# The last step of an iterated inverse, applied to a 16-column block as two products

**Profile.** One profiled execution on the slowest core, in us unless ns is written; L12 is line 12 of the kernel. 1 busy time (PEld: TensorE's weight loads), 2 busy tenths in 40 slices (PEclk: granted clock), 3 DMA queues, 4 the chain that ended last, 5 costly groups with the idle time before them and its releaser, 6 DMA issues. The chain is left out here.

```text
span 505.0 us, 16211 instructions
## 1 busy us (share of the span) xinstructions
PE 460.2 (91%) x7384; PEld 357.5 (71%) x7410; DVE 209.0 (41%) x490; ACT 172.2 (34%) x360; POOL 45.9 (9%) x57
## 2 busy tenths in 40 slices
PE   6298998999998999996999999999998998898987
PEld 2298665777876777875687877788885566676766
DVE  2667366244443334443226353132236651515342
ACT  1035740325530326530227441344424214242320
POOL 1211021002010002010002010000011020202020
PEclk9699999999999989999899999999999999989999
DMA  8930000000000000000000000000000000000001
GB/s 183 252 35 1 1 1 1 3 1 5 3 3 3 3 1 4 3 3 4 3 3 3 3 3 4 3 3 3 4 1 1 0 1 2 1 0 0 0 0 64
DMA packets 9368, 7.70 MB, mean 15 GB/s; under 512 B 5712, under 2 KB 8664, under 8 KB 8920
## 3 DMA queue, kind: packets, MB, share of 16 engines
q1 hardware_dynamic: 7752, 6.10, 5.3%
q10 hardware_dynamic: 1552, 0.60, 0.6%
HBM read 5.92 MB, written 0.79 MB: 13 GB/s over the span
## 5 line engine op out<-in xcount | busy, mean ns | idle before, releaser
L142 PE MATMUL bank<-clock_feed 128*128 128x512 bf16 (+2 forms) x397 | 114.5, 363 | 22.3 <-issue 6.3
L560 ACT COPY square<-bank 128x512 f32<-128x512 f32 x72 | 41.6, 586 | 131.2 <-PE bank L300 131.1
L300 PEld LDWEIGHTS bank<-step,square 64*64 64x64 f32 x2304 | 72.5, 135 | 14.5 <-issue 14.1
L300 PE MATMUL bank<-step,square 64*64 64x64 f32 x2304 | 82.0, 221 | 0.0
L142 PEld LDWEIGHTS bank<-clock_feed 128*128 128x128 bf16 x423 | 42.0, 103 | 54.7 <-issue 25.2
L496 DVE SCALAR_TENSOR_TENSOR step<-resid,square 128x512 f32<-128x512 f32 x60 | 41.0, 691 | 88.1 <-ACT square L560 88.1
L300 PEld LDWEIGHTS bank<-resid 64*64 64x64 f32 x1920 | 61.4, 136 | 12.1 <-issue 12.1
L300 PE MATMUL bank<-resid 64*64 64x64 f32 x1920 | 69.7, 223 | 0.0
L563 ACT ACTIVATE resid<-bank 128x512 f32<-128x512 f32 x72 | 42.6, 596 | 49.7 <-PE bank L300 49.5
L341 POOL TENSOR_TENSOR probs<-expd,row_inv 128x512 f32<-128x512 f32 x24 | 24.5, 1042 | 196.5 <-DVE row_inv L337 196.5
L241 PE MATMUL bank<-yT,wT 96*96 (+1 forms) x128 | 34.1, 398 | 0.0
(11 more groups left out here) (141 smaller groups left out, 484.2 us busy)
## 6 DMA issues: line engine op xcount, KB each, us to landing
pixels<-in_x_dram SPq DMA_DIRECT2D x3, 1024.0 KB, 13.1
out_dram<-y SPq DMA_DIRECT2D x4, 192.0 KB, 1.9
w_tok<-in_L_tok_W_dram SPq DMA_DIRECT2D x1, 576.0 KB, 18.7
qkv_raw<-in_L_attn_w_qkv_dram SPq DMA_DIRECT2D x1, 432.0 KB, 19.4
qkv_raw<-in_L_ffn_W_qkv_dram SPq DMA_DIRECT2D x1, 432.0 KB
b_raw<-in_L_ffn_B_lora_dram SPq DMA_DIRECT2D x6, 48.0 KB
proj_raw<-in_L_attn_w_proj_dram SPq DMA_DIRECT2D x1, 144.0 KB, 20.0
proj_raw<-in_L_ffn_W_proj_dram SPq DMA_DIRECT2D x1, 144.0 KB
```

Of the source, the lines that this page charges most:

```text
L142: pe.matmul(spare[:, 0:columns], clock_feed[:, 0:P], clock_feed[:, 0:columns], start=True, stop=True)
L300: t = pe.matmul(dst[halves[e], n * TOKENS:(n + 1) * TOKENS], lhsT[halves[e], c, n, :], rhs_of(e, n, b, pair), start=True, stop=True)
L560: act.copy(square[:, c, :, :], blocks(bank[c][:, :])).then_inc(square_copied[c], 1)
```

**Old kernel.**

- median of 3 runs: 505.77 us (504.95 to 508.25)
- span of the profiled execution: 505.0 us, mean granted clock 0.975
- TensorE matmul busy: 460.2 us (91%)
- TensorE weight load busy: 357.5 us (71%)
- VectorE busy: 209.0 us (41%)
- ScalarE busy: 172.2 us (34%)
- GpSimd busy: 45.9 us (9%)
- products with `kv_flat` as moving operand, 384 matmul instructions: 13.8 us busy
- ScalarE's copies into `resid`, 72: 42.6 us busy, 596 ns each
- VectorE's subtractions into `mixed`, 12: 3.4 us busy, 287 ns each

**Computes.**

```python
def _iterative_inv(mat, n_iter=6):
    L = mat.shape[-1]
    I = jnp.eye(L, dtype=mat.dtype)
    K = mat
    denom = jnp.max(jnp.sum(K, axis=-2), axis=-1)[:, :, None, None]
    V = 1.0 / denom * jnp.swapaxes(K, -1, -2)
    for _ in range(n_iter):
        KV = jnp.matmul(K, V)
        V = jnp.matmul(0.25 * V, 13.0 * I - jnp.matmul(KV, 15.0 * I - jnp.matmul(KV, 7.0 * I - KV)))
    return V
...
kernel_1 = softmax(einsum('bhnd,bhld->bhnl', q, keys_landmarks))
kernel_2 = softmax(einsum('bhmd,bhld->bhml', queries_landmarks, keys_landmarks))
kernel_3 = softmax(einsum('bhld,bhnd->bhln', queries_landmarks, k))
out = matmul(matmul(kernel_1, _iterative_inv(kernel_2)), matmul(kernel_3, v))
```

**Change tried.** In the last of the six steps the product of `square` and `step` is not formed, nor copied to `resid`. Instead `step` is multiplied with `kv` (16 columns), ScalarE copies the result (128x128) to `stepped`, and `square` is multiplied with `stepped` (16 columns). The quarter and the subtraction are done by VectorE in two instructions per group, one for each half of the blocks. `kv` is read 16 columns wide and loses its padding and the memset of it.

```diff
--- before.py
+++ after.py
@@ -168,8 +168,8 @@
 
         v_flat = sb("v_flat", [P, QUAD * DIM + PAD])
         v_round = v_flat[:, 0:QUAD * DIM].rearrange("p (b m) -> p b m", b=QUAD)
-        kv_flat = sb("kv_flat", [P, GROUPS * BLOCKS * HEAD + PAD])
-        kv = kv_flat[:, 0:GROUPS * BLOCKS * HEAD].rearrange("p (c n d) -> p c n d", c=GROUPS, n=BLOCKS)
+        kv = sb("kv", [P, GROUPS, BLOCKS, HEAD])
+        stepped = sb("stepped", [P, GROUPS, BLOCKS, HEAD])
         row_max = sb("row_max", [P, GROUPS, BLOCKS])
         row_sum = sb("row_sum", [P, GROUPS, BLOCKS])
         row_inv = sb("row_inv", [P, GROUPS, BLOCKS])
@@ -293,11 +293,11 @@
             if slot == SLOTS - 1:
                 t.then_inc(probsT_ready[c], 1)
 
-        def head_matmuls(pe, dst, lhsT, rhs_of, c):
+        def head_matmuls(pe, dst, lhsT, rhs_of, c, columns=TOKENS):
 
             for n, b, pair in chunk_blocks(c):
                 for e in range(2):
-                    t = pe.matmul(dst[halves[e], n * TOKENS:(n + 1) * TOKENS], lhsT[halves[e], c, n, :],
+                    t = pe.matmul(dst[halves[e], n * TOKENS:n * TOKENS + columns], lhsT[halves[e], c, n, :],
                                   rhs_of(e, n, b, pair), start=True, stop=True)
             return t
 
@@ -307,7 +307,10 @@
             return v_flat[halves[e], at:at + TOKENS]
 
         def kv_of(c):
-            return lambda e, n, b, pair: kv_flat[halves[e], (c * BLOCKS + n) * HEAD:(c * BLOCKS + n) * HEAD + TOKENS]
+            return lambda e, n, b, pair: kv[halves[e], c, n, :]
+
+        def stepped_of(c):
+            return lambda e, n, b, pair: stepped[halves[e], c, n, :]
 
         def transpose_mixed(pe, dst):
 
@@ -389,17 +392,21 @@
             else:
                 pe.wait_ge(square_copied[c], t + 1)
                 pe.wait_ge(step_ready[c], t + 1)
+                if t == STEPS - 1:
+                    pe.wait_ge(kv_moved, 1)
                 keep_clock(pe, bank[c], 1, feed)
-                head_matmuls(pe, bank[c], square, lambda e, n, b, pair: step[halves[e], c, n, :], c)\
-                    .then_inc(resid_ready[c], 1)
+                if t == STEPS - 1:
+                    head_matmuls(pe, bank[c], step, kv_of(c), c, HEAD).then_inc(resid_ready[c], 1)
+                else:
+                    head_matmuls(pe, bank[c], square, lambda e, n, b, pair: step[halves[e], c, n, :], c)\
+                        .then_inc(resid_ready[c], 1)
 
         def inverse_tail_pe(pe):
 
-            pe.wait_ge(kv_moved, 1)
             for c in range(GROUPS):
                 pe.wait_ge(resid_copied[c], STEPS)
                 keep_clock(pe, bank[c], 1, FEED_COLUMNS)
-                head_matmuls(pe, bank[c], resid, kv_of(c), c).then_inc(tail_ready[c], 1)
+                head_matmuls(pe, bank[c], square, stepped_of(c), c, HEAD).then_inc(tail_ready[c], 1)
 
 
 
@@ -547,8 +554,12 @@
             if inverse:
                 for c in range(GROUPS):
                     dve.wait_ge(tail_ready[c], 1)
-                    dve.tensor_tensor(mixed_of(c), narrow(kv[:, c, :, :]),
-                                      narrow(blocks(bank[c][:, :])[:, :, 0:HEAD]), ALU.subtract).then_inc(mixed_ready, 1)
+                    for m in range(2):
+                        own = slice(m * QUAD, (m + 1) * QUAD)
+                        last = dve.scalar_tensor_tensor(out=mixed[:, :, GROUPS * m + c, :],
+                                                        in0=blocks(bank[c][:, :])[:, own, 0:HEAD], scalar=-0.25,
+                                                        in1=kv[:, c, own, :], op0=ALU.mult, op1=ALU.add)
+                    last.then_inc(mixed_ready, 1)
 
         def nystrom_act(act, inverse, softmax, mix, before):
             for s in range(PHASES):
@@ -560,7 +571,11 @@
                             act.copy(square[:, c, :, :], blocks(bank[c][:, :])).then_inc(square_copied[c], 1)
                         else:
                             act.wait_ge(resid_ready[c], t + 1)
-                            act.mul(resid[:, c, :, :], blocks(bank[c][:, :]), 0.25).then_inc(resid_copied[c], 1)
+                            if t < STEPS - 1:
+                                act.mul(resid[:, c, :, :], blocks(bank[c][:, :]), 0.25).then_inc(resid_copied[c], 1)
+                            else:
+                                act.copy(stepped[:, c, :, :], blocks(bank[c][:, :])[:, :, 0:HEAD])\
+                                    .then_inc(resid_copied[c], 1)
                 if mix and s == MIX_AT:
                     act.wait_ge(mixedT_ready, 1)
                     for e in range(2):
@@ -596,7 +611,7 @@
 
         def nystrom_pool(pool, inverse, softmax):
             if inverse:
-                pool.tensor_copy(kv_flat[:, 0:GROUPS * BLOCKS * HEAD],
+                pool.tensor_copy(kv[:, :, :, :].rearrange("p c n d -> p (c n d)"),
                                  kv_next[:, :, :, :].rearrange("p c n d -> p (c n d)")).then_inc(kv_moved, 1)
             if softmax:
                 for c in range(GROUPS):
@@ -837,7 +852,6 @@
                     pool.memset(ident[:, :], 0.0).then_inc(ident_zeroed, 1)
                     pool.memset(clock_feed[:, :], 1.0).then_inc(feed_ready, 1)
                     pool.memset(v_flat[:, QUAD * DIM:], 0.0)
-                    pool.memset(kv_flat[:, GROUPS * BLOCKS * HEAD:], 0.0)
                     pool.memset(eps[:, :], EPS).then_inc(consts_ready, 1)
                     pool.memset(earlier[:, :, :], 1.0).then_inc(ident_zeroed, 1)
                     pool.wait_ge(ident_zeroed, 2)
```

**Predicted.** The prediction took TensorE to set the time where the change acts, through 24 products of 32 weight-load and matmul pairs. Saving 1.8 x 32 = 58 ns each, 1.4 us in all, 505.8 - 1.4 gave about 504.2 us, range 499.0 to 506.5.

**Outcome.** Slower: a run takes 2.3% more time than it did.

The kernel after takes 517.93 us (516.29 to 518.08), beside 506.19 us for the kernel before: a ratio of 1.0226, 95% interval 1.0195 to 1.0258. It is slower by 2.3%, and the time lies above the range of the prediction.

A forecast was written before the change was run, and what follows sets the result against it.

The forecast's parts named there:

- little else moves: Whole kernel: beside the 1.4 us saved in the 24 narrow products little changes, so 505.8 - 1.4 gives about 504.2 us.
- that rival: Thinner stream drops the granted clock: 12 tail products twice as long, 1.01 us more each, 516 us; slower by over 1%: 0.05.
- What narrow products save: In 24 last-step and tail products, loads every about 26.5 ns at 16 columns save 58 ns a product, 1.4 us in all.
- The rival that streaming sets the rate: Slope of 0.3 ns a column holds to 16: 0.46 us a product, all 11 us, 494.7 us; faster by over 1%: 0.2.
- ScalarE and VectorE are off the path: Last step: ScalarE's 0.60 us residual copy ends well before needed; the second DVE instruction per group fits under products or feeds.

**Why the prediction was wrong.**

The main cause of the measured 2.3% is TensorE's granted clock. In the profile the products of 16 columns are followed in all four rounds by a fall of the clock from 1.00 to 0.50 (from 2.4 to 1.2 GHz), which slows the products behind them. With both products streaming 64 columns again, and the two products, the short copy and the two VectorE instructions of the change kept, the kernel took 506.4 us, 1.0002 times the kernel before (0.9979 to 1.0026). So the reordering costs nothing that can be measured, and narrowness costs all of it. Of the 12.0 us between the spans of that kernel and the kernel after, 10.3 lie in the four rounds.

Point by point:

- **The step that failed** is that little else moves beside the 1.4 us saved: the clock was taken as full and to stay so, and a fall of it was named but put at nothing in the sum, with a chance of 0.05 for a kernel slower by over 1%. The clock did not stay: the change took three quarters of the streamed columns from six products of each round and kept the instructions, and the clock fell. TensorE's busy share did not show it coming. It was 3.93 of 3.93 us in the narrow products of the third round, at the full clock, and the clock fell behind them (in the last round, in the third of them). The kernel before already held a warning: near 180 us its clock falls from 1.00 to 0.50 with TensorE busy in all of the 9.5 us ahead. The Trainium skill, in "TensorE: Matmul & The Clock Gate", section "What's actually happening", says that the clock gate goes by how busy TensorE has lately been. The trace agrees on the two levels, 0.50 and 1.00, but here the clock fell behind a stretch that the profile shows as busy throughout.
- **The price of that rival was near by luck, its place only partly right.** For a fall of the clock the prediction had 516 us, from all twelve tail products (`square` times `stepped`) at twice their length; measured were 517.9. Only three of the twelve ran at 0.50, those of the last round, which came every 2.26 us instead of 1.31, 2.9 us in all. In the other three rounds the fall hit the products behind the first narrow ones (`step` times `kv`), which the change does not touch: the first of them took 2.1 to 2.4 us instead of 1.3, and the tail behind them was back at the full clock.
- **What narrow products save was forecast rightly as small, but 1.4 us was too much.** At the full clock three of them take 3.92 us instead of 4.04, so 0.04 us each, 24 x 0.04 = 1.0 us. It was expected that the weight loads of a product would start every 26.5 ns, close to the 26.3 of the products of 8 columns; they start every 28.3, with 16 columns as with 64, and the saving comes from the end of a product. Why 8 columns go faster stays open. The rival that streaming sets the rate, with 11 us to gain, is refuted by the same 28.3 ns. (The sum itself slipped a little: 505.8 - 1.4 is 504.4, not 504.2.) In the Trainium skill, "TensorE: Matmul & The Clock Gate", section "LDWEIGHTS (loading the stationary operand)", a load's time goes by its columns and not by its rows. The trace of the kernel before agrees: 131 ns for 8 rows of 64 columns, 134 ns for 64 rows.
- **That ScalarE and VectorE are off the path was right.** The copy of the narrow result takes 0.27 us instead of 0.60, and VectorE has two instructions of 0.22 us instead of one of 0.29. With 64 columns streamed both are there, and the time is that of the kernel before.

The other runs show what kept the clock up here. With the clock-feed matmuls (bf16 products that nobody reads) ahead of the narrow products doubled, the kernel took 517.7 us, and its clock still fell to 0.50 in three of four rounds. With the products 64 columns wide and those feeds left out, it took 496.0 us (ratio to the kernel before 0.9801, 0.9718 to 0.9884), and the clock stayed at 1.00 through these products. With both products 32 columns wide it stayed at 1.00 too, at 505.6 us. So in this kernel the products themselves held the clock, and beside products of 64 columns the feed at these 24 places only cost time.

Open stays how much of the fall belongs to each of the two products: with the tail alone narrow the time rose by 0.2% (interval across zero), with the other alone by 0.7%, and together by 2.3%. The same instructions met a fall in some rounds of one profile and none in others, and with the tail alone narrow ten executions of one kernel went from 504.6 to 510.9 us, so a single round settles nothing. Why the fall comes in one round and not in another no run here shows.

**What to carry to other kernels.**

Where the weight load sets the rate of small matmuls, fewer streamed columns save almost nothing (0.04 us of 1.34 here for a quarter of the columns) and may cost the clock of everything behind them, in instructions that the change never touched. When a change thins TensorE's stream, look at the granted clock of the stretch behind it first, and run it once with the old width and unread columns: that run parts the effect of the stream from that of the reordering. And test whether a clock-feed matmul is still needed where the products are dense: here 24 of them, taken out ahead of products of 64 columns, were worth 2% (1.2% to 2.8%).

**What the runs showed of the hardware.**

- The clock fell with TensorE busy all the time: 3.93 of 3.93 us in the narrow products, then a mean of 0.63 over the 4.59 us behind. An engine without gaps is not thereby an engine at full clock. The kernel before shows it once as well, with a mean of 0.60 over 180 to 184 us and only products of 64 columns or more in the 9.5 us ahead.
- Doubled bf16 feed (two matmuls of 128x128 weights and 384 columns ahead of each narrow product) did not hold the clock in three of four rounds (517.7 us). fp32 products of 64x64 weights and 64 columns, without a feed ahead of them, held it in all four (496.0 us).
- Taking a feed of 0.27 us out between two products of 64 columns saved 0.36 us each: the products then follow one another at 0.98 us, where with a feed between them each held TensorE for 1.08 us up to the feed.
